# Third x staged through the token buffer, the output bank read ahead of the third maximum, and two splits one step later

## The edit

- The third sequence's x is loaded into `x_tok` (the token buffer, free until step 11) instead of `xT_raw`, right after the first weight chunks have been read out of it. ACT writes its high part ahead of the steps, and its low part goes from POOL (step 1) to DVE (ahead of the first maximum).
- The fourth x is loaded at step 0 instead of 2 and split at steps 2 and 3 instead of 4 and 5; the first quarters of the third sequence's qkv move about half a step earlier.
- In the steps with maxima, DVE's transpose out of `o_ps` moves from behind the third maximum to ahead of it, and its `hT` turn moves from ahead of the third maximum to behind it. In step 0 the rotary product of `qkv(1, 1)` moves ahead of the third maximum.
- On ACT, splits (2, 1) and (3, 2) move one step on; the high parts of the weight chunks move ahead of a step's splits; in the steps behind the last scores (j of 32 and more), the layer norms move behind the third exponential.

```diff
-    0: "q12.2 |", 1: "q12.3 |", 2: "q20.0 | q20.1", 3: "q20.2 q20.3 | q21.0", 4: "q21.1 | q21.2 q21.3", ...
+    0: "q12.2 |", 1: "q12.3 | q20.0", 2: "q20.1 | q20.2", 3: "q20.3 | q21.0 q21.1", 4: "q21.2 | q21.3", ...
-SPLIT_STEP = {..., (2, 0): 6, (2, 1): 7, (2, 2): 8, (3, 0): 14, (3, 1): 15, (3, 2): 18}
+SPLIT_STEP = {..., (2, 0): 6, (2, 1): 8, (2, 2): 8, (3, 0): 14, (3, 1): 15, (3, 2): 19}
-X_HIGH_STEP, X_LOW_STEP = 4, 5
+X_HIGH_STEP, X_LOW_STEP = 2, 3
+        third_x = x_tok[:, :, :].rearrange("p t d -> p (t d)").rearrange("p (k s) -> p k s", k=KC)
@@ sync: ahead of the steps
+            sp.wait_ge(raw_lo, first_chunks)
+            sp.dma_start(third_x, xT[2]).then_inc(third_in, 16)
             fill_first((0,), (0,))
...
-            load_xT(2)
...
+                        else:
+                            sp.wait_ge(xT_lo_done, 3)
                         sp.dma_start(x_tok[:, :, :], x[b]).then_inc(x_in, 16)
...
-                if j == 2:
+                if j == 0:
                     load_xT(3)
@@ scalar
             qkv(1, 0)
             value_copy(0)
+            x_high(2)
...
-                for task in dense_of(j - 2):
-                    layer_norm(task)
+                if j < UNITS:
+                    for task in dense_of(j - 2):
+                        layer_norm(task)
                 if second:
                     exps(j - LAG_ST, 2)
+                if j >= UNITS:
+                    for task in dense_of(j - 2):
+                        layer_norm(task)
...
-                if j == 0:
-                    x_high(2)
...
+                for n in chunk_step:
+                    if chunk_step[n] == j:
+                        high(n)
                 for b in range(1, B):
                     for i in range(3):
                         if SPLIT_STEP[b, i] == j - 1:
...
-                for n in chunk_step:
-                    if chunk_step[n] == j:
-                        high(n)
@@ vector
-            def normalize(n):
+            def read_values(n):
                 dve.wait_ge(pv_done, 2 * n + 2)
                 dve.transpose(o_turn..., o_ps[:, :]).then_inc(o_read, 1)
+
+            def normalize(n):
                 dve.wait_ge(o_read, n + 1)
...
             rotate_add(3)
+            x_low(2)
...
-                for task in turns(j, False):
-                    if task[0] == "hT":
-                        turn(task)
+                if first and 0 <= j - LAG_PV and (j - LAG_PV) % 2:
+                    read_values((j - LAG_PV) // 2)
+                if j == 0:
+                    for kind, b, t in evacuated(j):
+                        qkv(b, t)
                 if first:
                     maximum(j, 2)
                 for task in turns(j, False):
-                    if task[0] == "yT":
+                    if task[0] in ("yT", "hT"):
                         turn(task)
-                for task in evacuated(j):
+                for task in evacuated(j) if j else ():
                     if task[0] == "qkv":
                         qkv(task[1], task[2])
@@ gpsimd
-                if j == 1:
-                    x_low(2)
```

More of the change, by code:

```diff
@@ L62 @@
 EVACUATED = {0: HEAD[1:]}
-SPLIT_STEP = {(1, 0): 0, (1, 1): 1, (1, 2): 2, (2, 0): 6, (2, 1): 7, (2, 2): 8, (3, 0): 14, (3, 1): 15, (3, 2): 18}
+SPLIT_STEP = {(1, 0): 0, (1, 1): 1, (1, 2): 2, (2, 0): 6, (2, 1): 8, (2, 2): 8, (3, 0): 14, (3, 1): 15, (3, 2): 19}
 FILL_STEP = {1: 3, 2: 11, 3: 20}
 CHUNK_STEP = (2, 3, 4, 5, 6, 7, 8, 9, 10, 12)
-X_HIGH_STEP, X_LOW_STEP = 4, 5
+X_HIGH_STEP, X_LOW_STEP = 2, 3
 KINDS = {"q": "qkv", "w": "wo", "y": "yT", "a": "adapt", "f": "ffn", "h": "hT", "m": "moe"}
@@ L149, in build @@
         first_in = [sem(f"first_in{i}") for i in range(4)]
-        xT_in, x_in, small_in, tab_in = sem("xT_in"), sem("x_in"), sem("small_in"), sem("tab_in")
+        xT_in, third_in, x_in, small_in, tab_in = sem("xT_in"), sem("third_in"), sem("x_in"), sem("small_in"), sem("tab_in")
         xT_hi_done, xT_lo_done = sem("xT_hi_done"), sem("xT_lo_done")
@@ L291, in load_xT @@
                 if b:
-                    sp.wait_ge(xT_lo_done, b)
+                    sp.wait_ge(xT_lo_done, min(b, 2))
                 sp.dma_start(xT_raw[:, :, :], xT[b]).then_inc(xT_in, 16)
@@ L614, in x_high @@
             def x_high(b):
-                act.wait_ge(xT_in, 16 * (b + 1))
                 if b == 2:
+                    act.wait_ge(third_in, 16)
                     act.wait_ge(acc_full, nth(("qkv", 0, 2), ACC) + 1)
-                act.activation(x_home[b][0], xT_raw[:, :, :], ACT.Copy).then_inc(xT_hi_done, 1)
+                else:
+                    act.wait_ge(xT_in, 16 * min(b + 1, 3))
+                act.activation(x_home[b][0], third_x if b == 2 else xT_raw[:, :, :], ACT.Copy).then_inc(xT_hi_done, 1)
             def value_copy(b):
@@ L831, in x_low @@
                 dve.wait_ge(xT_hi_done, b + 1)
-                dve.tensor_tensor(x_home[b][1], xT_raw[:, :, :], x_home[b][0].bitcast(F32),
+                dve.tensor_tensor(x_home[b][1], third_x if b == 2 else xT_raw[:, :, :], x_home[b][0].bitcast(F32),
                                   ALU.subtract).then_inc(xT_lo_done, 1)
@@ L1177, in split_first @@
                                    ALU.subtract).then_inc(rest_done, 1)
[L1179 to L1182, removed]
             def split_second(b, i):
```

## The computation

```python
qkv = einsum('bsd,od->bso', x, w_qkv)
q, k, v = split(qkv)                      # 32, 8 and 8 heads of 16
q, k = rope(q), rope(k)
k, v = repeat(k, 4), repeat(v, 4)
scores = where(causal, q @ k.T / 4, min)
attn = softmax(scores) @ v
y = layernorm(x + attn @ w_o.T)
gate = softmax(y @ W_gate.T)
w = relu(gate - sigmoid(y @ W_thr + b_thr) * 0.125)
w = w / where(sum(w) == 0, 1, sum(w))
moe = einsum('ner,ne,eor->no', y @ A_w, w, B_w) * 2
out = layernorm(y + y @ W_base.T + b_base + moe)
```

## Where the time went without the edit

| what | before |
|---|---|
| median of 3 runs | 237.39 us (235.84 to 241.34) |
| profiled execution: time | 237.03 us |
| profiled execution: span | 234.6 us |
| PE busy | 212.3 us (90% of the span) |
| DVE busy | 172.9 us (74%) |
| ACT busy | 120.9 us (52%) |
| POOL busy | 121.6 us (52%) |
| share of the chain that ended last | PE 57%, DVE 20%, POOL 8%, issue 7%, ACT 6% |

### Its profile

The page is one execution under the profiler, slowest core; times in us unless marked ns, Lnnn a source line. Parts: engine busy times, 40 slices in busy tenths (PEclk is TensorE's granted clock), DMA queues, the critical chain, the costliest instruction groups (busy, mean ns, idle before and its releaser), DMA issues.

```text
span 234.6 us, 5043 instructions
## 1 busy us (share of the span) xinstructions
PE 212.3 (90%) x1930; PEld 161.0 (69%) x1930; DVE 172.9 (74%) x355; ACT 120.9 (52%) x237; POOL 121.6 (52%) x182
## 2 busy tenths in 40 slices
PE   6999977999899999999699989999998997988990
PEld 6999967977577655687576656776665575766760
DVE  7796574679988888987748797987879655383764
ACT  4676244684967384566455333565533554414321
POOL 5000269498698666676853244574334377333312
PEclk9999997999999999999999999999999999799998
DMA  6907904762130845002003900211000031100103
GB/s 212 327 24 197 286 10 137 204 178 96 45 97 1 234 91 153 1 11 84 3 3 87 239 17 12 81 44 50 3 3 1 1 92 46 45 3 0 44 23 111
DMA packets 14823, 19.35 MB, mean 82 GB/s; under 512 B 2512, under 2 KB 8144, under 8 KB 14800
## 3 DMA queue, kind: packets, MB, share of 16 engines
q1 hardware_dynamic: 14224, 18.71, 27.3%
q10 hardware_dynamic: 576, 0.33, 0.5%
HBM read 8.93 MB, written 2.10 MB: 47 GB/s over the span
## 4 chain that ended last, share of the span: by engine, by line
PE 57%; DVE 20%; POOL 8%; issue 7%; ACT 6%; POOLq 0%; DVEq 0%; ACTq 0%
PE acc L388 9%; PE o_ps L527 8%; PE acc L390 7%; PE acc L389 7%; PE score L482 6%; DVE neg_max L868 4%; PE score L485 4%; PE st L507 3%; DVE o_turn L885 3%; PE score L571 2%; PE st L505 2%; DVE stats L927 2%; DVE raw L921 1%; DVE o_turn L889 1%; DVE roped_cos L853 1%
## 5 line engine op out<-in xcount | busy, mean ns | idle before, releaser
L868 DVE TENSOR_REDUCE neg_max<-score 128x2 f32<-128x512 f32 (+1 forms) x96 | 62.6, 678 | 26.1 <-PE score L485 25.8
L654 ACT ACTIVATE prob<-st 128x512 f32<-128x512 f32 x96 | 53.6, 593 | 39.2 <-PE st L507 37.1
L1196 POOL TENSOR_SCALAR_AFFINE_SELECT prob<-prob 128x512 f32<-128x512 f32 x64 | 42.4, 668 | 43.4 <-ACT prob L654 42.8
L482 PE MATMUL score<-k_aug,q_aug 96*128 96x128 bf16 (+1 forms) x256 | 44.7, 251 | 1.4 <-DVE neg_max L868 1.2
L485 PE MATMUL score<-mask_b,ident_b 128*128 128x128 bf16 x256 | 42.4, 222 | 0.0
L482 PEld LDWEIGHTS score<-k_aug,q_aug 96*128 96x128 bf16 x256 | 25.4, 99 | 11.0 <-DVE neg_max L868 4.0
L527 PE MATMUL o_ps<-prob,v_one 128*32 128x128 f32 (+1 forms) x512 | 27.4, 331 | 2.1 <-DVE o_turn L885 1.8
L485 PEld LDWEIGHTS score<-mask_b,ident_b 128*128 128x128 bf16 x256 | 25.5, 99 | 3.4
L527 PEld LDWEIGHTS o_ps<-prob,v_one 128*32 128x32 f32 x512 | 14.0, 109 | 16.4 <-issue 10.7
L507 PE MATMUL st<-q_aug,k_aug 98*128 98x512 bf16 x64 | 19.5, 385 | 1.4 <-ACT prob L654 1.4
L1166 POOL TENSOR_TENSOR swapped<-swapped,tables 128x512 f32<-128x512 f32 (+1 forms) x8 | 8.6, 1075 | 17.3 <-ACT swapped L644 17.3
(11 more groups left out here) (240 smaller groups left out, 555.4 us busy)
## 6 DMA issues: line engine op xcount, KB each, us to landing
q_aug<-part SPq DMA_DIRECT2D x21, 256.0 KB, 3.4
xT_raw<-in_xT SPq DMA_DIRECT2D x4, 512.0 KB, 4.3
x_tok<-in_x SPq DMA_DIRECT2D x4, 512.0 KB, 3.6
k_aug<-part SPq DMA_DIRECT2D x21, 64.0 KB, 3.1
raw<-in_wo SPq DMA_DIRECT2D x4, 256.0 KB, 5.6
raw<-in_wb SPq DMA_DIRECT2D x4, 256.0 KB, 3.5
out<-raw SPq DMA_DIRECT2D x4, 256.0 KB, 2.1
q_aug<-part SPq DMA_DIRECT2D x6, 128.0 KB, 2.4
```

The costliest lines, as they stand in the source:

```text
L482: pe.matmul(score[use % 2][:, i * width:(i + 1) * width], q[0:ROWS, R * g + r, t * P:(t + 1) * P], k[0:ROWS, g, 0:width], start=True, stop ...
L654: act.activation(prob[:, i, n * 512:(n + 1) * 512], st[use % 2][:, :], ACT.Exp, scale=SCALE).then_inc(exp_done, 1)
L868: dve.tensor_reduce(neg_max[:, n % 2, at:at + heads, t], score[use % 2][:, :].rearrange("p (h k) -> p h k", h=heads), AX.X, ALU.max, negat ...
L1196: pool.affine_select(out=v, in_=v, compare_op=ALU.is_ge, fill=0.0, base=0, pattern=[[0, R], [1, P]], channel_multiplier=-1).then_inc(maske ...
```

## Forecast, written ahead of the run

TensorE was taken to bound the kernel, 212.3 of 234.6 us being its unchanged work. Gains of 1.9 + 3.3 + 1.0 + 0.8 = 7.0, less 2 for new waits, left 5: 232.4 us, 80% range 229.0 to 236.2.

## On the chip

The edit saved 5.5% of the run time.

| what | before | after |
|---|---|---|
| median | 237.44 us (235.84 to 241.34) | 223.55 us (223.32 to 225.0) |
| ratio | | 0.945, 95% interval 0.938 to 0.952 |
| profiled execution: time, span | 237.03, 234.6 us | 223.77, 221.7 us |
| PE busy | 212.3 us | 207.5 us |
| PE idle (span less busy) | 22.3 us | 14.2 us |

The kernel became 13.9 us faster, 5.5%. Medians are of all executions; ratios and their intervals compare the undisturbed executions alone, without those in a slower state (here the one of 241.34 us). Between the two profiled executions the span fell by 12.9 us: 8.1 us less idle time of PE and 4.8 us less busy time, with the same 1930 matmuls.

What follows compares the result with a forecast made beforehand.

Steps and rivals of the forecast that it cites:

- the low part of the third x: TensorE's wait for POOL's late low part: moved to DVE ahead of the first maximum, the whole 1.9 us comes back.
- the waits for an exponential: ACT standing at two splits and a layer norm, exponentials queued behind: 3.4 + 1.4 us of waits, 3.3 counted as won.
- DVE's order: Transpose out of the output bank read earlier: most of 1.8 us, counted 1.0 because the third maximum is held up.
- the clock: TensorE at 0.76 clock from 37 to 44 us, after the low part's idle: half of 1.7 us returns, 0.8.
- Two microseconds taken off for new waits: On PE: other waits that the removed gaps had covered appear, so 2 us come off the sum of 7.0.
- The third maximum held up by 0.7 us: On DVE: the transpose moved ahead delays the third maximum by 0.7 us, so its gain counts only 1.0.
- The feared loss: Third maximum and next scores 0.7 us late in about 14 places, 9.9 us, about 242; slower by over 2%: 0.03.

## Looking back

### Why the prediction was wrong

The prediction had 232.4 us in a range of 229.0 to 236.2; the kernel took 223.55. The direction and most of the places were right, the size was off by more than a factor of two: it forecast 5 us, and 13.9 were measured. The main cause of the gain is that TensorE no longer stops for other engines at three large gaps and a handful of small ones, which took its idle time from 22.3 to 14.2 us (8.1 us less), and that two stretches of 3.41 us at half the clock, each of which had followed such a gap, are gone (1.7 us each, 3.4 together). The clock is the smaller part: the kernel before's execution with the highest mean clock, 0.990, still took 235.99 us. In the forecast's own terms the measured sizes are 1.9 us for the low part of the third x (forecast 1.9), 4.2 for the waits for an exponential (3.3), 3.0 for DVE's order (1.0) and 3.4 for the clock (0.8): 12.5 of the 12.9 us between the profiles, with nothing to be taken off (2). It also took TensorE's 212.3 us of work as fixed, and 4.8 of them went. Point by point:

- **Two microseconds taken off for new waits.** The prediction took 2 off its sum of 7.0 because PE would meet waits that the gaps had covered. One came, in one step: a wait for a maximum of 0.29 us became one of 0.95, where a wait of 0.58 for the transpose had gone. No other wait grew by more than 0.3 us, and the lead that a step won was kept to the end but for dips of 0.4. The 2 us were an assumption without a row behind it. Nearly every gap on the engine that sets the end, with the others having slack, was worth its whole length.
- **The clock counted once, and by half.** The prediction saw the lower clock behind the first gap and counted 0.8 of 1.7 us for it; it did not look at the clock row behind the other gaps. In the trace before, the half clock from 198.39 to 201.80 us, behind the gap of 1.42 us near the end, cost another 1.7. With the third x and the rotary product of step 0 both put back, the half-clock stretch returned from 37.49 to 40.90 us and the kernel took 228.22 us; with the splits put back another one followed the gap at step 19 and it took 228.25 us. Granted clock: 0.981 before, 0.997 after. That is the profiled pair; the kernel before's executions ranged from 0.955 to 0.990, so the clock's share differs from one execution to the next.
- **The third maximum held up by 0.7 us.** The prediction set the transpose's 0.7 us against its gain and counted 1.0 us for DVE's order. With that order alone put back the kernel took 226.81 us, so it is worth 3.3 us (3.0 in the trace), about three times as much. Two things were missed. The transpose takes 0.7 us, but it held the third maximum up by 0.15 us on average and by no more than 0.61, because DVE mostly had time there. And with the transpose and the h turn's wait for ACT (0.73 us) out of the way, what follows on DVE came earlier: TensorE's two waits for the residual fell from 0.7 to 0.2 us each, in steps 23 and 31, which became 0.83 and 0.84 us shorter and for which the sum had no term. Which share belongs to the turn and which to the transpose was not tried apart.
- **The waits for an exponential, 3.3 of 4.8 us.** The mechanism was right (ACT executes in order and stood at a split or a layer norm) and the discount unneeded: these waits fell to 0.6 us, 4.2 less. The late split of the fourth sequence carries most of it: with both splits put back step 19 took 8.61 us against 5.15, 1.9 of the difference idle time of TensorE and 1.6 more busy time, at half clock. The move of the earlier split brought 0.4 us at most. With the layer norms ahead of the third exponential again the kernel took 227.44 us; in the trace that order cost 1.2 us, with no half clock behind the gap.
- **The low part of the third x, 1.9 us.** The size was right, the reason was half of it. With the third x alone put back the kernel took only 225.64 us, and PE waited 0.5 us for the low part. POOL, which then makes it, is released by a rotary product of DVE that the change also moved ahead; only with both put back does PE wait 1.9 us again. On DVE the low part takes 1.22 us where POOL took 2.34. The Trainium skill, "Trainium Architecture — The Big Picture", section "The five engines, in one table", calls GpSimd about two times slower than VectorE in streaming elementwise work; this trace agrees, with 1.9 times.

The feared loss, some 242 us by a third maximum that comes 0.7 us late in 14 places (9.9 us), did not come: the transpose moved ahead of a third maximum in 13 steps, and the delays sum to 1.9 us.

Put back one at a time, the parts nearly add up in the traces. From TensorE's first score matmul to the end they cost 4.45 us (third x and rotary product), 3.04 (DVE's order), 1.22 (layer norms) and 3.44 (splits), 12.15 in all, where the kernels before and after differ by 12.92. By the medians they cost 4.7, 3.3, 3.9 and 4.7 us, 16.5 in all, but these are not like for like: the first and the last were timed on another chip, where the kernel before itself took some 1% longer, and three of the four executions with the layer norms put back ran at a mean clock of 0.981, the profiled one at 0.992.

Of the 4.8 us of busy time that went, 3.4 are the half-clock stretches. The other 1.4 are not settled; 0.5 lie ahead of the first score matmul, and a part is time in steps such as 23 and 31 (0.3 us each) in which the same matmuls are shown busy for longer. The Trainium skill, "Perfetto Trace Analysis", section "Identifying the Most-Contended Engine", warns that matmul busy share measures PE's distance from its peak badly; here the same 1930 matmuls were busy 212.3 and 207.5 us, and the 1.4 us of that which the clock does not explain agree.

### What to carry to other kernels

Where one engine is 90% busy and sets the end, list every gap on it, with the instruction that another engine's queue was standing at, and count each at its full length unless a row names the wait that takes over. Then look at the granted clock behind each gap, and price a half-clock stretch beside the gap. An operation that needs an early result of the limiting engine (here the transpose out of the output bank) can move ahead of one that waits for a late result; here that cost the later one 0.15 us on average, because the queue would mostly have waited there. When kernels with one part put back are to be added up, set their traces side by side from a common point, since the chip, the first loads and the clock move the whole time by as much as a part is worth.

### What the runs showed of the hardware

- The granted clock was either 1.00 or 0.50 of full speed, 2.4 or 1.2 GHz, with nothing between; slices such as 0.76 are mixtures. The Trainium skill, "TensorE: Matmul & The Clock Gate", section "What's actually happening", says the same of the gate, and these traces agree.
- The clock fell when PE was busy again, 0.1 to 2.2 us behind the end of a gap: behind gaps of 1.9 us (at 34.6 us in the kernel before) and even of 1.42 us followed by another of 0.31 (at 194.8 us), and it stayed down for 3.41 us, once for 6.83.
- The same gap had no fixed result. The gap of 1.99 us at the late split was followed by full clock in the kernel before, by 3.41 us at half with the splits put back, and by 6.83 us at half in the kernel before with an earlier gap filled. What decides it is open.
- Filling a wait with matmuls whose result nobody reads kept the clock whole behind it (step 3 took 3.85 us and not 5.05), but the whole kernel gained nothing that can be measured (ratio 0.998, 0.993 to 1.002); in the profiled execution the clock fell behind another gap instead.
